# The causal attention of a two-part layer: from an iteration per batch to one slot loop over all 128 heads

## The chip, the cores and the metric

The kernel runs on one core of one Trainium2 chip, as one launch. The metric is device time in microseconds (us) of that core. Three runs of the kernel before gave 3972.05, 3980.94 and 3984.1 us; the median is 3980.94.

## What is computed

The input is x of 8 batches x 512 rows x 128 channels. The output is x plus an attention block plus a six-layer block, both on the layer-normed x. The change concerns the attention block alone:

```python
k, q, v = (split_heads(xn @ W + b) for W, b in ((Wk, bk), (Wq, bq), (Wv, bv)))   # 16 heads of 8 channels
att = einsum('bhtd,bhsd->bhts', q, k) / sqrt(8)
att = softmax(where(causal, att, -10000.0), axis=-1)
y = einsum('bhts,bhsd->bhtd', att, v)             # 512 x 512 a head, 8 x 16 = 128 heads
x = x + (merge_heads(y) @ Wp + bp) + six_layers(xn)
```

## The kernel before

Four stages follow each other: `layernorm_to_state`, `causal_attention` (L116 to L507), `layers` (six layers of windowed attention and a gated network, most of the time) and `finish`. Only `causal_attention` is changed.

The scores must be near float32, so q and k are each split into three bf16 parts (`split_parts`, L431: cast, subtract, cast, subtract, cast; L442 to L446, on VectorE). The parts go to DRAM (`scratch`, L221) and come back as `stacked` (L229), in which a head has 72 rows (8 channels by 9 pairs of parts), so that one bf16 matmul with 72 rows gives q times k.

Softmax is done in two passes over a head. The **row pass** (`pass_one`, L286) makes the lower triangle of the scores with the queries as output rows, 1280 columns in three PSUM banks' worth of tiles, with the mask added by a matmul with the identity (L280); VectorE takes the maximum of each row (`row_maxima`, L448, reductions L454). The maxima of 16 heads are negated, as a bf16 part and a rest (L480 to L484), turned by TensorE (L341), copied by ScalarE (L400), stored in DRAM (L234) and loaded (L236) as two further rows of `stacked`. The **key pass** (`pass_two`, L298) then makes the scores turned around with 74 rows, so that the maximum is already subtracted, and ScalarE takes the exponential of each bank (L393). `values` (L306, matmuls L313) multiplies four heads at once by v and a column of ones, in 32-column strips of the array; the result is copied (L404), turned (L329), divided by the sum (L490, L494), turned back (L364), copied (L408), projected (L368) and added to `x_rows` (L500).

The order is an iteration per batch: iteration i holds the projections of batch i, the row pass of batch i-1 and the key pass of batch i-2, head by head, for ten iterations. Inside one, the key part of head h-1 comes after the whole row part of head h; values of a group come after its fourth head; the last turn, the division, the turn back, the projection and the addition stand one behind the other at the iteration's end.

PSUM has eight banks: two for row scores (used in turn), three for key scores, one for values, and two (`MISC_A`, `MISC_B`) for all small uses. Every wait is written by hand as a count of a semaphore.

SP issues all DMAs. Per batch: 6 stores of parts of 384 KB, 4 loads of `stacked` of 576 KB, the store and the load of the maxima. GpSimd has one instruction in this stage, the fill of ones (L507).

Of the kernel before, what the change touches and what calls it, by code (L numbers as in the profile page):

```python
# [115 lines left out]
def causal_attention(nc, wk, bk, wq, bq, wv, bv, wp, bp, causal_masks, x_rows, state, ident, psum):  # L116

# [9 lines left out]
    SKEW = 1  # L127
    GH = 4
    VW = 32
    LANES = 8  # L130
    SCALE = float(D) ** -0.5

    MAX_BANKS, EXP_BANKS, VALUES, MISC_A, MISC_B = (0, 1), (2, 3, 4), 5, 6, 7
# [3 lines left out]
    with ExitStack() as ctx:  # L137
# [9 lines left out]
        masks = sb("att_masks", [P, 2, P], BF16)  # L147
        identb = sb("att_identb", [P, P], BF16)
        xs = sb("att_x", [P, N])
# [3 lines left out]
        v_rows = sb("att_v", [P, 2, NT, P])  # L153
        vx = sb("att_vx", [P, NT, H, VW])
        stacked = sb("att_stacked", [P, 2, 2, H, N], BF16)
        top = sb("att_top", [P, NT, H])
        low = sb("att_low", [P, NT, H])
        neg = sb("att_neg", [P, NT, 2, H], BF16)
        neg_t = sb("att_neg_t", [2 * H, N], BF16)
        probs_t = sb("att_probs_t", [P, LANES, NT * (NT + 1) // 2 * P])  # L160
        o_ext = sb("att_o_ext", [P, N])
# [5 lines left out]
        scratch_neg = nc.dram_tensor("att_scratch_neg", (2, 2 * H, N), BF16, kind="Internal").ap()  # L167

        loaded, consts, ones_set = sem("a_loaded"), sem("a_consts"), sem("a_ones")
        x_copied, q_raw, k_raw, v_raw = sem("a_x_copied"), sem("a_q_raw"), sem("a_k_raw"), sem("a_v_raw")  # L170
        q_biased, k_biased, v_ready, vx_ready = sem("a_q_biased"), sem("a_k_biased"), sem("a_v_ready"), sem("a_vx_ready")
# [7 lines left out]
        neg_stored, neg_in = sem("a_neg_stored"), sem("a_neg_in")  # L179
# [14 lines left out]
        def groups_at(slot):  # L194

            g, t = slot - SKEW - 5, slot - SKEW - 6
            g = g // GH if g >= 0 and g % GH == 0 else None
            t = t // GH if t >= 0 and t % GH == 0 else None
            return g, t
        SLOTS = H + SKEW + 3  # L200

# [3 lines left out]
        def _(sp):  # L205
            def row(v):
                return v.rearrange("(o c) -> o c", o=1).broadcast_to([P, P])
            for dst, src in ((w[:, 0], wq), (w[:, 1], wk), (w[:, 2], wv), (w[:, 3], wp),
                             (bias[:, 0:1], bq.rearrange("(c o) -> c o", o=1)), (bias[:, 1:2], bk.rearrange("(c o) -> c o", o=1)),
                             (bias_rows[:, 0], row(bv)), (bias_rows[:, 1], row(bp)),  # L210
                             (rest[:, 0, 0:2 * P], causal_masks.rearrange("p a k -> p (a k)"))):
                sp.dma_start(dst, src).then_inc(loaded, 16)

            def iteration(i, par, prep, pass1, pass2):
                if prep:
                    for j in range(2):
                        sp.wait_ge(split[j], i + 1)
                        dst = scratch[par, j].rearrange("p (a b) n -> p a b n", a=PARTS)
                        for a in range(PARTS):
                            src = parts[:, 0, a:a + 1].broadcast_to([P, PARTS, N]) if j == 0 else parts[:, 1]  # L220
                            sp.dma_start(dst[:, a], src).then_inc(stored[j], 16)  # L221
                    for j in range(2):
                        sp.wait_ge(stored[j], 48 * i + 48)
                    sp.wait_ge(ones_set, 1)
                    for c in range(2):
                        if pass2:
                            sp.wait_ge(key_scores, 48 * (i - 2) + 24 * (c + 1))
                        for j in range(2):
                            sp.dma_start(stacked[0:KR, par, j, 8 * c:8 * c + 8, :],  # L229
                                         scratch[par, j].rearrange("(h d) a n -> (d a) h n", d=D)[:, 8 * c:8 * c + 8]) \  # L230
                                .then_inc(stacked_in[c][par], 16)
# [10 lines left out]
        def _(pe):  # L242
# [3 lines left out]
            def iteration(i, par, prep, pass1, pass2):  # L246
# [98 lines left out]
                for s in range(SLOTS):  # L345
                    if s == 0 and prep:
                        prepare_qk()
# [1037 lines left out]
```

## Time and profile before

| | us |
|---|---|
| median of three runs | 3980.94 |
| the profiled execution | 3987.73 |
| its span in the trace | 3985.5 |
| TensorE (PE) busy in the span | 3656.4 |
| VectorE (DVE) busy | 2997.3 |
| GpSimd (POOL) busy | 2734.5 |
| ScalarE (ACT) busy | 2197.4 |

Times of events are counted from the span's start. Busy is the time in which an engine had an instruction running. In the rows further down, PEclk is the share of full clock that TensorE was granted, 1.0 for 2.4 GHz and 0.5 for 1.2 GHz; PEld is TensorE's loading of weights; SPq is the issue of a DMA by SyncE. A timeline row gives start and length in us, engine, line, operation, output and input, the shape of the first, how many instructions are merged, and in brackets how long the engine had been idle and what released it.

### The profile page before, as it was taken

What the parts mean: (1) busy time and instruction counts of PE and PEld (TensorE: products, weight loads), DVE (VectorE), ACT (ScalarE), POOL (GpSimd) and SP (SyncE); (2) the same over time, 40 slices, a digit from 0 to 9 for tenths busy, and PEclk for the clock granted to TensorE, in tenths of its full rate; (3) what the DMA queues carried; (4) which work ended last, traced back from release to release, by engine and by line L of the source; (5) the groups of instructions that cost most, each with busy time, mean ns of one, the idle gap of its engine ahead of it and who ended that gap; (6) DMA issues with size and microseconds to landing.
All of it is one profiled execution on the core that took longest, in us unless ns stands there. A gap on an engine that the chain in (4) does not pass through costs nothing. (4 is left out here: it accounts for less than half of the span.)

```text
span 3985.5 us, 120994 instructions
## 1 busy us (share of the span) xinstructions
PE 3656.4 (92%) x50144; PEld 2810.7 (71%) x50144; DVE 2997.3 (75%) x4973; ACT 2197.4 (55%) x4126; POOL 2734.5 (69%) x4049
## 2 busy tenths in 40 slices
PE   2787786999999999999999999999999999999997
PEld 1555555777777777777777777777777777777774
DVE  5655637887787878787887878887878778888872
ACT  0243453565656565565656565565656565665653
POOL 1000007988888888888888888888888887888880
PEclk7788988999999999999999999999999999999998
DMA  3322201000000000000000000000000000000000
GB/s 104 83 69 81 65 14 46 2 2 2 7 8 2 18 2 2 13 2 18 2 2 7 8 2 18 2 2 13 2 18 2 2 7 8 2 8 2 2 2 22
DMA packets 70703, 67.61 MB, mean 17 GB/s; under 512 B 5374, under 2 KB 65148, under 8 KB 70140
## 3 DMA queue, kind: packets, MB, share of 16 engines
q1 hardware_dynamic: 70156, 59.87, 5.4%
q8 instruction: 398, 6.52, 0.7%
q14 instruction: 149, 1.22, 0.1%
HBM read 38.63 MB, written 21.23 MB: 15 GB/s over the span
## 5 line engine op out<-in xcount | busy, mean ns | idle before, releaser
L1191 POOL TENSOR_TENSOR rot_a<-rot_a,rot_b 128x1024 f32<-128x1024 f32 x384 | 908.6, 2366 | 165.4 <-DVE rot_b L1051 165.4
L782 PEld LDWEIGHTS psum<-z_t,m_of 128*128 128x128 f32 x6144 | 714.8, 191 | 127.6 <-issue 127.6
L782 PE MATMUL psum<-z_t,m_of 128*128 128x128 f32 x6144 | 787.7, 281 | 0.0
L697 PE MATMUL psum<-wqk,xs 128*128 128x256 f32 x3072 | 756.0, 390 | 14.3 <-DMA wqk<-w_qkv 13.3
L1200 POOL TENSOR_TENSOR rot_a<-rot_a,rnorm 128x1024 f32<-128x1024 f32 x384 | 730.4, 1902 | 27.8 <-POOL rnorm L1221 0.4
L926 ACT COPY q_t<-psum 128x512 f32<-128x512 f32 x384 | 224.0, 583 | 849.6 <-PE psum L714 849.6
L697 PEld LDWEIGHTS psum<-wqk,xs 128*128 128x128 f32 x3072 | 575.1, 198 | 83.8 <-issue 13.5
L950 ACT COPY z_t<-psum 128x512 f32<-128x512 f32 x768 | 412.5, 589 | 316.2 <-PE psum L765 314.8
L714 PE MATMUL psum<-ident,rot_a 128*128 128x128 f32 x3072 | 433.6, 286 | 116.7 <-POOL rot_a L1200 116.7
L1051 DVE TENSOR_TENSOR rot_a<-psum,rotary_table 128x512 f32<-128x512 f32 x768 | 522.3, 680 | 22.5 <-ACT sq L918 18.6
L1051 DVE TENSOR_TENSOR rot_b<-psum,rotary_table 128x512 f32<-128x512 f32 x768 | 521.6, 679 | 0.0
L1069 DVE TENSOR_REDUCE score_max<-psum 128x8 f32<-128x512 f32 x384 | 265.4, 691 | 319.7 <-PE psum L750 318.5
L918 ACT ACTIVATE sq<-psum 128x512 f32<-128x512 f32 x768 | 448.0, 594 | 55.8 <-PE psum L697 37.4
L1061 DVE TENSOR_REDUCE norm_sums<-sq 128x16 f32<-128x1024 f32 x384 | 451.7, 1176 | 0.0
L714 PEld LDWEIGHTS psum<-ident,rot_a 128*128 128x128 f32 x3072 | 339.4, 144 | 155.9 <-POOL rot_a L1200 126.2
L765 PE MATMUL psum<-probs_t,rows_of 32*128 32x256 f32 x6144 | 440.0, 400 | 0.5 <-DVE probs L1078 0.5
L1251 POOL TENSOR_TENSOR probs<-probs,rden 128x512 f32<-128x512 f32 x384 | 400.3, 1043 | 21.8 <-DVE rden L1106 21.7
L1180 POOL TENSOR_TENSOR rotary_table<-rotary_base,scales 128x512 f32<-128x512 f32 x12 | 15.0, 1275 | 550.4 <-DMA scales<-k_scale 550.4
L765 PEld LDWEIGHTS psum<-probs_t,rows_of 32*128 32x128 f32 x6144 | 277.5, 184 | 161.0 <-issue 150.8
L281 PE MATMUL psum<-att_stacked 74*128 74x128 bf16 (+5 forms) x1792 | 282.4, 268 | 82.0 <-DVE att_top L454 68.4
L750 PE MATMUL psum<-k_t,q_t 64*32 64x64 f32 x24576 | 329.7, 224 | 0.0
L454 DVE TENSOR_REDUCE att_top<-psum 128x1 f32<-128x512 f32 (+3 forms) x512 | 216.6, 483 | 149.6 <-PE psum L281 148.9
(134 smaller groups left out, 5496.2 us busy)
## 6 DMA issues: line engine op xcount, KB each, us to landing
att_scratch<-att_parts SPq DMA_DIRECT2D x48, 384.0 KB, 3.3
att_stacked<-att_scratch SPq DMA_DIRECT2D x32, 576.0 KB
wqk<-w_qkv SPq DMA_DIRECT2D x24, 256.0 KB, 3.3
wvt<-w_vt SPq DMA_DIRECT2D x6, 512.0 KB, 4.3
wo<-w_o SPq DMA_DIRECT2D x6, 512.0 KB, 5.7
out<-x_rows SPq DMA_DIRECT2D x8, 256.0 KB, 3.0
w<-w SPq DMA_DIRECT2D x6, 341.0 KB
w<-w SPq DMA_DIRECT2D x12, 64.0 KB
```

Source lines behind the costliest of these rows:

```text
L697: last = pe.matmul(psum[:, RAW_A + half, i * 2 * P:(i + 1) * 2 * P], xs[:, u.n % 2, PAD + t * P:PAD + (t + 1) * P], wqk[:, u.pair].rearran ...
L714: last = pe.transpose(psum[:, (Q_BANK, K_BANK)[j], t * P:(t + 1) * P], src[:, t, j, :], ident[:])
L750: last = pe.matmul(psum[W * w:W * w + W, SCORE + h, t * GK:(t + 1) * GK], q_t[rows, u.two, q0:q0 + W], k_t[rows, u.two, q0:q0 + GK], start ...
L765: last = pe.matmul(psum[:, SHARED + w, 0:N // 2], rows_of[rows, u.n % 2, u.member, own, :], probs_t[rows, u.group % 2, 2 * u.member + own] ...
L782: last = pe.matmul(psum[:, OUT, u.member * P:(u.member + 1) * P], m_of[:, u.layer % 2, h, GROUP * second + i, :], z_t[:, u.two, 2 * i + h, :],
L918: act.square(sq[:, u.two, half * N:(half + 1) * N], psum[:, RAW_A + half, :]).then_inc(squared[half], 1)
L950: act.copy(z_t[:, u.two, :, i * W:(i + 2) * W].rearrange("p a (w q) -> p w a q", w=2), psum[:, SHARED + i:SHARED + i + 2, 0:N // 2].rearra ...
L1051: last = dve.tensor_tensor(dst.rearrange("p (a h d) -> p a h d", a=4, h=2), raw_v, tab.unsqueeze(2).broadcast_to([P, 4, 2, DH]), ALU.mult)
L1061: dve.tensor_reduce(sums[:, (u.g // 2) % 2, 16 * u.two:16 * u.two + 16], sq[:, u.two, :].rearrange("p (a d) -> p a d", d=DH), AX.X, ALU.ad ...
L1191: pool.tensor_tensor(a, a, b[:, :, ::-1, :], ALU.add).then_inc(rotated, 1)
L1200: pool.tensor_tensor(a, a, rnorm[:, (u.g // 2) % 4, 16 * u.two:16 * u.two + 16].unsqueeze(2) .broadcast_to([P, 16, DH]), ALU.mult).then_in ...
L1251: pool.tensor_tensor(p, p, rden[:, u.two, :].unsqueeze(2).broadcast_to([P, 8, GK]), ALU.mult) \
```

## The change

The ten iterations are replaced on every engine by one loop over slots, s from -20 to 149. Head g (0 to 127, across all batches) has its row scores and maxima in slot g, its key scores and exponentials in slot g+12. The three row banks and three key banks alternate: row part 0, key part 0, row part 1, key part 1, row part 2, key part 2, each waiting for the same bank's use one head earlier. Values of four heads are issued in four slots, one block of keys in each. Small uses share one bank, `MISC`, at most one a slot (`SLOT_OF`), each waiting for the reader of the one before. Maxima are turned for 8 heads at a time, in two halves a batch. Each engine does its small step at the start of a slot, ahead of its maxima or exponentials, for what TensorE issued at the end of the slot before.

Besides the order: the five steps of a split go from VectorE to GpSimd, which does its fill of ones behind the splits of batch 0; the store and load of the maxima go from SP to ScalarE's queue, the load one slot after the store; projections read `state` directly, without the copy L464; v's bias is added straight into `vx`, which is doubled, without the copy L460; `o_ext` and `neg_t` are doubled; the masks arrive in a tile of their own and are cast before bp is added to `x_rows`. The shapes of the score, value, turn and projection matmuls stay.

```diff
-    SKEW = 1
-    GH = 4
+    GH, GROUPS = 4, 4
     VW = 32
     LANES = 8
+    HALF = H // 2
     SCALE = float(D) ** -0.5
-    MAX_BANKS, EXP_BANKS, VALUES, MISC_A, MISC_B = (0, 1), (2, 3, 4), 5, 6, 7
+    TOTAL = B * H
+    KEY_LAG = 12
+    VALUE_LAG = KEY_LAG + GH
+    SLOT_OF = {"q": -20, "k": -19, "v": 3, "top": 9, "turn": VALUE_LAG + 6, "back": VALUE_LAG + 20, "out": VALUE_LAG + 21}
+    FIRST, LAST = SLOT_OF["q"], H * (B - 1) + SLOT_OF["out"] + 1
+    MAX_BANKS, EXP_BANKS, VALUES, MISC = (0, 1, 2), (3, 4, 5), 6, 7
...
-        def iterations(eng, iteration):
-            iteration(0, 0, True, False, False)
-            iteration(1, 1, True, True, False)
-            for i in range(2, B):
-                iteration(i, i % 2, True, True, True)
-            iteration(B, 0, False, True, True)
-            iteration(B + 1, 1, False, False, True)
...
+            def load_stacked(b, c):
+                if b is None:
+                    return
+                sp.wait_ge(stored[0], 48 * (b + 1))
+                sp.wait_ge(stored[1], 48 * (b + 1))
+                sp.wait_ge(ones_set, 1)
+                if b >= 2:
+                    sp.wait_ge(key_scores, 3 * (H * (b - 2) + HALF * (c + 1)))
+                for j in range(2):
+                    sp.dma_start(stacked[0:KR, b % 2, j, HALF * c:HALF * c + HALF, :],
+                                 scratch[b % 2, j].rearrange("(h d) a n -> (d a) h n", d=D)[:, HALF * c:HALF * c + HALF]) \
+                        .then_inc(stacked_in[c][b % 2], 16)
+            for s in range(FIRST, LAST):
+                store_parts(batch_at(s, SLOT_OF["q"] + 3), 0)
+                store_parts(batch_at(s, SLOT_OF["k"] + 7), 1)
+                load_stacked(batch_at(s, -8), 0)
+                load_stacked(batch_at(s, -5), 1)
...
+            def take_misc(s):
+                before = [use for use in MISC_USES if use[0] < s]
+                if before:
+                    pe.wait_ge(before[-1][1], before[-1][2])
...
+            def row_part(g, j):
+                if g is None:
+                    return
+                b, h = divmod(g, H)
+                if j == 0 and h % HALF == 0:
+                    pe.wait_ge(stacked_in[h // HALF][b % 2], 32 * (b // 2 + 1))
+                if g:
...
+            def key_part(g, j):
+                if g is None:
+                    return
+                b, h = divmod(g, H)
+                if j == 0 and h % HALF == 0:
+                    pe.wait_ge(neg_in[h // HALF], 16 * (b + 1))
+                if g:
...
+            def values(g, t):
+                if g is None:
+                    return
+                b = g // GROUPS
+                if t == 0:
+                    pe.wait_ge(key_exp, 3 * GH * (g + 1))
+                    if g % GROUPS == 0:
+                        pe.wait_ge(v_ready, b + 1)
+                    if g:
+                        pe.wait_ge(o_copied, g)
...
+            for s in range(FIRST, LAST):
+                turn_maxima(s, half_at(s, SLOT_OF["top"]))
+                for j in range(3):
+                    row_part(head_at(s, 0), j)
+                    key_part(head_at(s, KEY_LAG), j)
+                for t in range(NT):
+                    values(group_at(s, VALUE_LAG + t), t)
+                project_q(s, batch_at(s, SLOT_OF["q"]))
+                project_k(s, batch_at(s, SLOT_OF["k"]))
+                project_v(s, batch_at(s, SLOT_OF["v"]))
+                turn_output(s, group_at(s, SLOT_OF["turn"]))
+                turn_back(s, batch_at(s, SLOT_OF["back"]))
+                project_out(s, batch_at(s, SLOT_OF["out"]))
...
+            def copy_maxima(k):
+                if k is None:
+                    return
+                act.wait_ge(neg_turned, k + 1)
+                if k > 1:
+                    act.wait_ge(neg_stored, 16 * (k - 1))
+                act.copy(neg_t[:, k % 2, :], psum[0:2 * HALF, MISC, 0:N // 2].bitcast(BF16)).then_inc(neg_t_ready, 1)
+                b, c = divmod(k, 2)
+                act.wait_ge(neg_t_ready, k + 1)
+                act.dma_start(scratch_neg[b % 2, c], neg_t[:, c, :]).then_inc(neg_stored, 16)
+            def load_maxima(k):
+                if k is None:
+                    return
+                b, c = divmod(k, 2)
+                act.wait_ge(neg_stored, 16 * (k + 1))
+                act.dma_start(stacked[KR:KR + 2, b % 2, 0, HALF * c:HALF * c + HALF, :],
+                              scratch_neg[b % 2, c].rearrange("(a h) n -> a h n", a=2)).then_inc(neg_in[c], 16)
...
+            for s in range(FIRST, LAST + 1):
+                load_maxima(half_at(s, SLOT_OF["top"] + 1))
+                copy_maxima(half_at(s, SLOT_OF["top"]))
+                copy_output(group_at(s, VALUE_LAG + NT))
+                copy_turned_back(batch_at(s, SLOT_OF["back"] + 1))
+                add_bias(batch_at(s, SLOT_OF["q"] + 1), 0)
+                add_bias(batch_at(s, SLOT_OF["k"] + 1), 1)
+                for j in range(3):
+                    exps(head_at(s, KEY_LAG), j)
...
+            for s in range(FIRST, LAST + 1):
+                negate(half_at(s, HALF))
+                divide_output(group_at(s, SLOT_OF["turn"] + 1))
+                add_value_bias(batch_at(s, SLOT_OF["v"] + 1))
+                add_output(batch_at(s, SLOT_OF["out"] + 1))
+                for j in range(3):
+                    row_maxima(head_at(s, 0), j)
...
+            def split_parts(b, j):
+                pool.wait_ge((q_biased, k_biased)[j], b + 1)
+                if b:
+                    pool.wait_ge(stored[j], 48 * b)
+                done = 8 * b + 4 * j
+                pool.tensor_copy(parts[:, j, 0], f32s[:, j]).then_inc(split_step, 1)
+                pool.wait_ge(split_step, done + 1)
+                pool.tensor_tensor(rest[:, j], f32s[:, j], parts[:, j, 0], ALU.subtract).then_inc(split_step, 1)
...
+            for b in range(B):
+                for j in range(2):
+                    split_parts(b, j)
+                if b == 0:
+                    pool.wait_ge(split[0], 1)
+                    pool.wait_ge(split[1], 1)
+                    pool.memset(stacked[64:96, :, 1], 1.0).then_inc(ones_set, 1)
+                    pool.wait_ge(ones_set, 1)
```

## Rows read from the trace of the kernel before

**Rows 1.** Stretches: length, busy us of PE, PEld, DVE, ACT, POOL; PEclk, DMA share, GB/s

```profile
122.20:567.30 445.10, 354.69 (x3671) 248.97 (x3669) 250.18 (x612) 186.55 (x392) 0.00 (x0) 0.88 0.24 66
567.30:601.30 34.00, 28.99 (x322) 17.16 (x321) 3.17 (x10) 22.78 (x53) 0.00 (x0) 1.00 0.00 1
191.90:198.70 6.80, 4.83 (x30) 4.19 (x30) 6.49 (x14) 1.45 (x3) 0.00 (x0) 0.50 0.56 191
253.30:277.20 23.90, 21.27 (x140) 15.85 (x144) 14.59 (x33) 8.78 (x18) 0.00 (x0) 0.50 0.28 100
277.20:301.00 23.80, 19.84 (x256) 14.20 (x252) 14.36 (x36) 12.06 (x26) 0.00 (x0) 1.00 0.22 51
```

**Rows 2.** Timeline of TensorE at full clock

```profile
205.61 0.23 PE L281 MATMUL psum<-att_stacked 72*128 72x128 bf16 x1 [0.44 <-DVE att_top L454]
...
207.15 0.22 PE L281 MATMUL psum<-att_stacked 72*128 72x128 bf16 x1
207.81 0.23 PE L281 MATMUL psum<-att_stacked 72*128 72x128 bf16 x1 [0.44 <-DVE att_top L454]
...
208.88 2.36 PE L313 MATMUL psum<-att_probs_t,att_vx 128*32 128x512 f32 x32
211.17 0.34 PE L281 MATMUL psum<-att_stacked 72*128 72x384 bf16 x1
...
213.39 0.60 PE L329 MATMUL psum<-ident,att_o_ext 128*128 128x128 f32 x4
213.83 0.33 PE L281 MATMUL psum<-att_stacked 72*128 72x384 bf16 x1
```

**Rows 3.** Timelines of VectorE in row passes and ScalarE in the last key pass

```profile
97.44 1.73 DVE L454 TENSOR_REDUCE att_top<-psum 128x1 f32<-128x512 f32 x4 [0.48 <-PE psum L281]
...
583.79 5.14 ACT L393 ACTIVATE att_probs_t<-psum 128x512 f32<-128x512 f32 x12
```

**Rows 4.** Timeline of SyncE: DMA issues

```profile
476.07 22.98 SPq L229 DMA_DIRECT2D att_stacked<-att_scratch  x4
499.44 0.32 SPq L234 DMA_DIRECT2D att_scratch_neg<-att_neg_t  x1
507.11 0.23 SPq L236 DMA_DIRECT2D att_stacked<-att_scratch_neg  x1
...
560.00 0.31 SPq L234 DMA_DIRECT2D att_scratch_neg<-att_neg_t  x1
561.46 0.22 SPq L236 DMA_DIRECT2D att_stacked<-att_scratch_neg  x1
```

**Rows 5.** Timeline of VectorE, the first step of a split

```profile
83.25 0.41 DVE L442 CAST att_parts<-att_qk 128x512 bf16<-128x512 f32 x1
```

**Rows 6.** Groups of the page, GpSimd

```profile
L1251 POOL TENSOR_TENSOR probs<-probs,rden 128x512 f32<-128x512 f32 x384 | 400.3, 1043 | 21.8 <-DVE rden L1106 21.7
```

**Rows 7.** Timeline of the start of the attention

```profile
43.75 13.74 POOL L507 MEMSET att_stacked<- 32x16384 bf16 x1 [43.32 <-POOLq L53]
...
54.65 3.00 DVE L424 CAST att_masks<-att_rest 128x256 bf16<-128x256 f32 x1
57.57 0.21 DVE L425 CAST att_identb<-ident 128x128 bf16<-128x128 f32 x1
...
60.28 1.92 PE L259 MATMUL psum<-att_x,att_w 128*128 128x512 f32 x2
...
60.59 0.69 ACT L384 ACTIVATE att_qk<-psum,att_bias 128x512 f32<-128x512 f32 x1 [17.10 <-PE psum L258]
...
72.04 3.27 SPq L229 DMA_DIRECT2D att_stacked<-att_scratch  x4
...
80.85 0.50 PE L281 MATMUL psum<-att_stacked 72*128 72x384 bf16 x1 [9.27 <-DMA att_stacked<-att_scratch]
```

**Rows 8.** Timelines of TensorE and VectorE, end of the attention

```profile
593.71 2.36 PE L313 MATMUL psum<-att_probs_t,att_vx 128*32 128x512 f32 x32 [0.89 <-issue]
...
600.62 0.69 DVE L500 TENSOR_TENSOR x_rows<-psum,x_rows 128x512 f32<-128x512 f32 x1 [2.58 <-PE psum L368]
```

More of the change, by code:

```diff
@@ L239, in _, with store_parts @@
-            iterations(sp, iteration)
+            def store_parts(b, j):
+                if b is None:
+                    return
+                sp.wait_ge(split[j], b + 1)
+                if b >= 2:
+                    for c in range(2):
+                        sp.wait_ge(stacked_in[c][b % 2], 32 * (b // 2))
+                dst = scratch[b % 2, j].rearrange("p (a b) n -> p a b n", a=PARTS)
+                for a in range(PARTS):
+                    src = parts[:, 0, a:a + 1].broadcast_to([P, PARTS, N]) if j == 0 else parts[:, 1]
+                    sp.dma_start(dst[:, a], src).then_inc(stored[j], 16)
@@ new lines, in turn_back, with project_out @@
+            def turn_back(s, b):
+                if b is None:
+                    return
+                take_misc(s)
+                pe.wait_ge(o_ready, GROUPS * (b + 1))
+                for t in range(NT):
+                    last = pe.transpose(psum[:, MISC, t * P:(t + 1) * P], o_rows[:, t, :], ident[:])
+                last.then_inc(o_back, 1)
+            def project_out(s, b):
+                if b is None:
+                    return
+                pe.wait_ge(o_t_ready, b + 1)
+                for t in range(NT):
+                    last = pe.matmul(psum[:, MISC, t * P:(t + 1) * P], o_t[:, t * P:(t + 1) * P], w[:, 3],
+                                     start=True, stop=True)
+                last.then_inc(out_made, 1)
@@ new lines, in _ @@
+            for s in range(FIRST, LAST):
[3 more added lines that the diff above has]
+                    key_part(head_at(s, KEY_LAG), j)
+                for t in range(NT):
+                    values(group_at(s, VALUE_LAG + t), t)
[5 more added lines that the diff above has]
+                project_out(s, batch_at(s, SLOT_OF["out"]))
@@ L503, in _, with row_maxima, negate @@
-            iterations(dve, iteration)
+            def row_maxima(g, j):
+                if g is None:
+                    return
+                h = g % H
+                dve.wait_ge(row_scores, 3 * g + j + 1)
+                for t, c0 in ROW_USES[j]:
+                    last = dve.tensor_reduce(top[:, t, h:h + 1], psum[:, MAX_BANKS[j], c0:c0 + (t + 1) * P], AX.X, ALU.max)
+                last.then_inc(row_max, 1)
+            def negate(k):
+                if k is None:
+                    return
+                c = k % 2
+                dve.wait_ge(row_max, 3 * HALF * (k + 1))
+                if k > 1:
+                    dve.wait_ge(neg_turned, k - 1)
+                tops = top[:, :, HALF * c:HALF * c + HALF]
+                dve.tensor_scalar(neg[:, :, c, 0], tops, -1.0, None, ALU.mult).then_inc(neg_step, 1)
+                dve.wait_ge(neg_step, 2 * k + 1)
+                dve.tensor_tensor(low[:], tops, neg[:, :, c, 0], ALU.add).then_inc(neg_step, 1)
+                dve.wait_ge(neg_step, 2 * k + 2)
+                dve.tensor_scalar(neg[:, :, c, 1], low[:], -1.0, None, ALU.mult).then_inc(neg_ready, 1)
```

426 lines of the change are left out of this document (164 added, 262 removed).

## The prediction, made before the changed kernel was seen

> **What bounds the kernel now.** I read the busy time by stretch first, then the two timelines of TensorE and VectorE inside one stretch, then the queue of the DMAs. Only the causal attention changes; it runs from 43.7 us to 601.3 us of the span (the first stretch of [rows 1] starts in it, the second ends it), and the 3384 us behind it keep their code. Inside it, seven iterations that hold a row pass take 445.1 us, 63.6 us each, and the last, with key passes alone, 34.0 us [rows 1]. In the seven TensorE counts 354.7 us busy, VectorE 250.2, ScalarE 186.6 [rows 1]: no engine is full, so the order of the work sets the time. How TensorE's time is lost is seen in the timeline. Between 205.61 and 207.15 it issues the row scores of one head and the key scores of another without a gap, then stands until VectorE gives a bank back, and starts the next head at 207.81, 2.20 us after the last [rows 2]. VectorE meanwhile shows four maxima in 1.73 us and 0.48 us of waiting for scores [rows 3]: with two banks for the row scores each waits for the other. The remainder of an iteration is the chain at its end (values, turn, divide, turn back, project, add, then the next batch's projections), in which most engines wait.
>
> **The price of TensorE's work at full clock**, since the new loop gives every other engine a slot of slack:
> - Row and key scores of a head: 22 matmuls from 205.61 to one step past 207.15, 1.60 us [rows 2].
> - Values of four heads: 208.88 to 211.17, 2.29 us [rows 2], or 0.57 a head. They are now issued in four pieces in four slots. An estimate from the gaps beside them in the same timeline: going into these matmuls and coming out again costs 0.19 us more than staying among the others, and there are three more such pairs a group: 0.14 a slot.
> - Turning one group of four heads: 213.39 to 213.83 plus the step in, 0.5 us, 0.12 a slot [rows 2].
> - Once a batch: the q and k projections about 1.0 us each (one takes 1.92 at 1.2 GHz, in a row given with the start below), v and output about 0.9 each (twice the eight-column-block work of a turn), turning back 0.5, two turns of maxima 0.25 each: 4.8, 0.30 a slot.
>
> Together 1.60 + 0.57 + 0.14 + 0.12 + 0.30 = 2.73 us. I take 2.8, for waits of a few hundredths on semaphores. That is 44.8 us a batch where an iteration now takes 63.6.
>
> **What must hide under 2.8 us.** VectorE: 1.73 us of maxima [rows 3]; the other jobs come one a slot and none exceeds 0.7 us, so at most 2.4. The splits leave it, and so do the copies of x and v; costed at nothing on VectorE, since it is no bound. ScalarE: twelve exponentials took 5.14 us [rows 3], 1.28 a head; a copy of 0.6 or a bias of 0.7 in most slots gives at most 2.0; its two new DMAs a half, issued in 0.2 to 0.3 us each as on SP [rows 4], fit. A key bank is asked for again a whole slot later, so none of this reaches TensorE. GpSimd: ten instructions a batch. The trace has no cast of this shape on it; the bounds are VectorE's 0.41 [rows 5] and GpSimd's own 1.04 for 128x512 [rows 6], and I take 1.04 for all since that row is the engine's own: 10.4 us in 44.8. SP's queue: q's stores follow the split, k's stores about five microseconds later, the loads of a half wait for the keys two batches back. Loads of four took 8.8 us to the first score [rows 7] and have half a batch. If GpSimd were slower, a batch's splits would need over 30 us more before they mattered.
>
> Splits beside VectorE are the place where a rule speaks against the edit. The trace has a cast of 128x256 on VectorE that took 3.00 us, ended at 57.65, just after GpSimd's fill that ran from 43.75 to 57.49, and the next cast, of half the size, took 0.21 [rows 7]. The Trainium skill (SBUF — State Buffer, section "SBUF: two separate sides") says that some VectorE instructions and GpSimd's share one pair of ports, which one of them holds for a whole instruction. By that rule the three small steps of a negation could each wait for one split step, some 3 us sixteen times, and if a third of it came through the sum would be 16 us longer; by the rows VectorE has 1.0 us of slack in each slot and three banks, and I charge nothing.
>
> **The start.** Now q is biased at 61.28, and the first score starts at 80.85 [rows 7]. In the new kernel the fill comes later, so the slow cast shrinks by 2.7 us and the copy of x (0.6 us with its gap) is gone: q is biased at 58.0 and k, whose projection takes 1.92 [rows 7] and now waits for q's bias in the one bank, at 60.8. GpSimd splits q until 63.3 and k until 68.5, then fills (13.74 us [rows 7], now on the path) until 82.3. From the issue of the loads to the first score 8.8 us [rows 7]: slot 0 at 91.1, against 80.85. With the bounds for the splits it is 86 to 94.
>
> **The sum.** Slots 0 to 11 have row scores alone: VectorE 12 x 1.73 plus one addition and one negation, 22.1; TensorE, if it is at 1.2 GHz, 12 x 1.6 plus v, 21.2; with the handovers 24. Slot 12 at 115.1. Then 116 slots of 2.8: 324.8, to 439.9. I add 8.5 us for 17 us at 1.2 GHz, between a stretch of 6.8 and one of 23.9 that the present iterations show [rows 1]. Then 12 slots without row scores: 0.8 + 0.57 + 0.19 + 0.1 = 1.65 each against 1.28 on ScalarE, 19.8, to 468.2. The end is as now, from the values of the last group at 593.71 to 601.31, 7.6 [rows 8], plus 0.6 for the last exponential: the attention ends at 476.4. That is 124.9 us earlier. The profiled execution took 3987.7, so 3862.8; it lies 6.8 above the median of the runs shown, so **3856** as a median. What comes after is not delayed or helped: its first loads are issued at its own start.
>
> **The rivals.**
> - **ScalarE stands behind its own store.** One slot after it issued the store of the maxima, ScalarE waits for it to land before the load, with all exponentials behind it. Now such a store issued at 499.44, right behind four loads of 576 KB issued from 476.07 to 499.05, let its load go only at 507.11, 7.7 us later; one without such traffic needed 1.5 (560.00 to 561.46) [rows 4]. For: it still meets the same 16 engines, and k's part stores are issued near slot 1, where one of the two stores a batch goes. Against: the big loads are released by key scores in slots 3 and 11, between the maxima's slots 1 and 9. If each took 7.7, ScalarE would wait 5.4, TensorE lose 4.5 after its slack, 16 times, 72 us: 3928. If only the odd halves, 3892. The Trainium skill (DMA: Bandwidth & Descriptors, section "Issuing engines are not separate DMA queues") states that DMAs of all issuing engines end on the same 16 engines and interleave; by that rule moving the store to ScalarE's queue saves nothing by itself. No run shows yet whether two queues do. Chance 0.14.
> - **The slot keeps one handover.** If the wait of 0.44 that TensorE has in each head now [rows 2] stayed in another form, a slot would be 3.2 and the sum 46 us more: 3902. For: four engines must meet in each slot. Against: one head of slack in each of six banks. Chance 0.15.
> - **The clock: slower than before.** From 253.3 to 277.2 TensorE ran at 1.2 GHz although it had work nearly all the time (21.3 of 23.9 us), issuing 140 matmuls where the next 23.8 us at 2.4 GHz had 256 [rows 1]. It fell after the waits at an iteration's start. If the new loop, entered at 1.2 GHz after the row-only slots, stayed there, a slot would be 5.2: 116 x 2.4 is 278, less the 8.5 charged, some 4126. It turns into a loss once 52 of the 116 slots are at the low clock. For: that stretch. Against: elsewhere it came back within 6.8 us [rows 1], and the new loop has no wait of 3 us in it. Chance 0.04.
> - **It does not do what it says**, some wait in the order ties the slots to the old pace: about 3980. Chance 0.03.
>
> **The numbers.** The forecast has 0.64 with its own range 3822 to 3885 (slot 2.6 to 3.0, slot 0 at 86 to 94). The 8-in-10 range leaves out the clock rival and the last one and reaches the full first rival: 3822 to 3930. About 0.3%, 12 us, is what a measurement of this kernel can tell from no change. Faster 0.93, within it 0.02, slower 0.05.
>
> **What would show it.** In the profile of the changed kernel: slot 0's first scores near 91 us with GpSimd's fill just before; eight batches 44 to 46 us apart in steady state; TensorE at 0.97 to 1.0 of its clock there and its waits for VectorE's maxima near zero; ScalarE's wait for the DMA of the maxima a few tenths; the attention's end near 476. A period of 50 us or more, a wait of several microseconds on ScalarE's load of the maxima, or a clock of 0.5 inside the loop would each make the prediction wrong at a named term.

## The result, and the profile after

The changed kernel takes 3855.86 us (median of four runs, 3854.76 to 3857.11), the kernel before 3982.52 in the same comparison; the ratio is 0.9686, interval 0.9664 to 0.9709. The prediction was 3856, faster. The attention now ends at 467.7 us of the span (before: 601.3, the last of [rows 8]); what follows takes 3386.3 us instead of 3384.2.

Stretches of the changed kernel (length, busy us of PE, PEld, DVE, ACT, POOL, then PEclk, DMA share and GB/s): slots 0 to 11, the entry of the key scores, slots 13 to 126, the end, and a single batch out of the middle.

```profile
88.40:111.40 23.00, 21.67 (x147) 15.08 (x147) 21.02 (x53) 0.57 (x1) 0.00 (x0) 0.57 0.76 207
111.40:121.70 10.30, 4.56 (x27) 3.16 (x28) 1.88 (x6) 1.90 (x4) 0.00 (x0) 0.54 0.37 85
121.70:433.30 311.60, 311.10 (x3715) 217.44 (x3713) 225.17 (x566) 196.08 (x401) 49.44 (x60) 1.00 0.34 94
433.30:467.70 34.40, 29.95 (x332) 18.16 (x330) 6.30 (x20) 21.68 (x47) 0.00 (x0) 0.97 0.01 2
216.80:261.50 44.70, 44.70 (x533) 31.14 (x536) 31.94 (x82) 27.90 (x58) 8.23 (x10) 1.00 0.39 109
```

Against [rows 1], seven iterations of 63.6 us with TensorE busy for 354.7 of 445.1: a batch now takes 44.7 us, and TensorE is busy in 44.70 of 44.70, at full clock. The timeline of TensorE in two slots shows what takes the place of [rows 2]; no row of it has an idle time in brackets:

```profile
216.78 1.06 PE L336 MATMUL psum<-att_probs_t,att_vx 128*32 128x512 f32 x8
...
217.66 0.39 PE L358 MATMUL psum<-att_identb,att_neg 128*16 128x128 bf16 x4
...
217.98 0.34 PE L297 MATMUL psum<-att_stacked 72*128 72x384 bf16 x1
...
219.68 0.85 PE L336 MATMUL psum<-att_probs_t,att_vx 128*32 128x384 f32 x8
...
220.46 0.34 PE L297 MATMUL psum<-att_stacked 72*128 72x384 bf16 x1
```

216.78 to 217.66 is the first quarter of a group's values, 219.68 to 220.46 the second; between 217.98 and 219.68 a slot's row and key scores run through. The wait for a bank before each head is gone. Its price in [rows 2] is more than the 0.44 us in brackets, which count only from the end of the last matmul: from start to start the head comes 0.66 us after the matmul at 207.15, where the usual step is 0.06, so 0.60 us a head was lost.

The start, whose rows answer to [rows 7]:

```profile
48.96 0.29 DVE L470 CAST att_masks<-att_mask_rows 128x256 bf16<-128x256 f32 x1 [1.82 <-DMA att_mask_rows<-causal_masks]
...
53.87 2.04 PE L270 MATMUL psum<-state,att_w 128*128 128x512 f32 x2 [12.56 <-DVE x_rows L472]
56.01 0.69 ACT L403 ACTIVATE att_qk<-psum,att_bias 128x512 f32<-128x512 f32 x1 [13.87 <-PE psum L270]
...
56.77 0.61 POOL L551 CAST att_parts<-att_qk 128x512 bf16<-128x512 f32 x1 [56.33 <-ACT att_qk L403]
57.45 1.15 POOL L553 TENSOR_TENSOR att_rest<-att_qk,att_parts 128x512 f32<-128x512 f32 x1
...
65.69 13.74 POOL L567 MEMSET att_stacked<- 32x16384 bf16 x1
...
79.52 3.27 SPq L245 DMA_DIRECT2D att_stacked<-att_scratch  x4
...
88.40 0.50 PE L297 MATMUL psum<-att_stacked 72*128 72x384 bf16 x1 [23.86 <-DMA att_stacked<-att_scratch]
```

The cast of the masks takes 0.29 us where it took 3.00, GpSimd's cast and subtraction 0.61 and 1.15 us, and its fill, 13.74 us, now lies between the splits and the loads, so the first scores come at 88.40 instead of 80.85.

One wait is new. Before slot 12's key scores the maxima of the first half batch must be back. ScalarE and TensorE (and VectorE's next maxima) at that point:

```profile
105.63 0.57 ACT L413 COPY att_neg_t<-psum 16x512 bf16<-16x512 bf16 x1 [39.29 <-PE psum L358]
...
106.24 0.35 ACTq L416 DMA_DIRECT2D att_scratch_neg<-att_neg_t  x1
...
112.97 0.46 ACTq L424 DMA_DIRECT2D att_stacked<-att_scratch_neg  x1
...
117.14 0.29 PE L296 MATMUL psum<-att_masks,att_identb 128*128 128x128 bf16 x1 [5.95 <-DMA att_stacked<-att_scratch_neg]
...
118.53 0.76 DVE L482 TENSOR_REDUCE att_top<-psum 128x1 f32<-128x384 f32 x2 [6.47 <-PE psum L297]
```

The store issued at 106.24 lands after 6.7 us, the load issued at 112.97 after 4.2; four loads of 576 KB for batch 1 had been issued from 101.58 to 105.16. From batch 2 on such loads wait for key scores of two batches earlier; those of batch 1 wait for nothing of the kind (`if b >= 2` in `load_stacked`), and so they meet the first maxima. TensorE stood for 5.95 us. In the steady slots the same pair looks like this (the last row is ScalarE's next exponential, with its wait for the store):

```profile
130.47 0.31 ACTq L416 DMA_DIRECT2D att_scratch_neg<-att_neg_t  x1
...
131.90 0.24 ACTq L424 DMA_DIRECT2D att_stacked<-att_scratch_neg  x1
...
173.46 0.31 ACTq L416 DMA_DIRECT2D att_scratch_neg<-att_neg_t  x1
...
177.89 0.23 ACTq L424 DMA_DIRECT2D att_stacked<-att_scratch_neg  x1
178.17 2.70 ACT L451 ACTIVATE att_probs_t<-psum 128x512 f32<-128x512 f32 x6 [2.99 <-DMA att_scratch_neg<-att_neg_t]
```

### The profile page after: what moved, and what is told of

Its sections match the earlier page's. It is cut to its first block and busy times, and to the rows that moved or that the text cites. A ratio compares the mean times of both kernels' runs of the same rounds, so it can differ in the third digit from the quotient of the medians.

```text
span 3854.0 us, 121109 instructions
## 1 busy us (share of the span) xinstructions
PE 3611.4 (94%) x50176; PEld 2778.4 (72%) x50176; DVE 2957.3 (77%) x4901; ACT 2208.1 (57%) x4134; POOL 2799.9 (73%) x4129
## 5 line engine op out<-in xcount | busy, mean ns | idle before, releaser
L1159 DVE STREAM_TRANSPOSE probs_t<-probs 128x512 f32<-128x512 f32 x384 | 269.7, 702 | 74.3 <-POOL probs L1312 74.2
L811 PEld LDWEIGHTS psum<-k_t,q_t 64*32 64x32 f32 x24576 | 267.7, 105 | 80.8 <-issue 80.8
L1149 DVE TENSOR_REDUCE den<-probs 128x8 f32<-128x512 f32 x384 | 259.2, 675 | 45.4 <-ACT probs L1003 45.0
```

The lines of the kernel that those rows point to most:

```text
L811: last = pe.matmul(psum[W * w:W * w + W, SCORE + h, t * GK:(t + 1) * GK], q_t[rows, u.two, q0:q0 + W], k_t[rows, u.two, q0:q0 + GK], start ...
```

## The experiments

All were timed beside the kernel before. That kernel differed from comparison to comparison (3986.78, 3978.23, 3984.63 us), so each time is set against 0.9686 of the one beside it, which stands for the changed kernel there: 3861.6 for no_masks, two_banks_grouped, split_on_vector and values_at_once, 3853.3 for two_banks, three_banks_grouped, fill_first and hold_loads, 3859.5 for the others. The ratio to before is given with its interval. The intervals reach 9 to 15 us to each side, so a difference of two variants under some 15 us is not shown by the times alone. The stages behind the attention keep their code, yet took 3381 to 3391 us in the traces. The table therefore also gives the end of the attention in each trace (one execution), which leaves them out.

| kernel | time | against the changed kernel | end of the attention | against 467.7 |
|---|---|---|---|---|
| no_masks | 3808.75 | -53 | 420.2 | -47.5 |
| two_banks_grouped | 3939.25 | +78 | 551.3 | +83.5 |
| two_banks | 3877.03 | +24 | 487.0 | +19.3 |
| three_banks_grouped | 3855.64 | +2 | 466.5 | -1.2 |
| split_on_vector | 3879.62 | +18 | 494.3 | +26.5 |
| maxima_on_sync | 3851.18 | -8 | 463.1 | -4.7 |
| hold_loads | 3850.04 | -3 | 463.6 | -4.2 |
| values_at_once | 3844.87 | -17 | 453.8 | -14.0 |
| fill_first | 3852.89 | 0 | 465.5 | -2.2 |
| short_start | 3842.44 | -17 | 457.0 | -10.7 |
| three_together | 3826.56 | -33 | 442.6 | -25.1 |
| before_split_gpsimd | 3964.50 | (-20 against before) | 577.6 | (-23.8 against 601.3) |

### Is TensorE the bound of a slot?

```diff
-                        if on_mask:
-                            pe.matmul(dst, identb[:], mask, start=True, stop=True)
...
-                                       start=not on_mask, stop=True, skip_group_check=on_mask)
+                                       start=True, stop=True)
```

> Leaves out the eight mask matmuls of every slot (four in the row part, four in the key part), so the diagonal blocks are not masked. Theory (in the steady slots TensorE is busy without a gap and nothing else bounds them): 8 x 0.058 = 0.46 us less a slot over 116 slots, slots of about 2.33 us, 45 to 53 us less, 3803 to 3811. Rival (VectorE with its maxima and one small job is close behind, so a shorter TensorE slot only uncovers it): slots of 2.6 or more, less than 25 us gained, above 3830.

Measured: 3808.75 us, ratio 0.9547 (0.9525 to 0.9568), 53 us less. Slots 48 to 111 took 2.33 us on average in its trace, where the changed kernel took 2.75. 50 us of its middle:

```profile
200.00:250.00 50.00, 49.30 (x535) 30.31 (x533) 42.49 (x108) 34.70 (x77) 14.18 (x17) 1.00 0.50 149
```

VectorE is now busy for 85% of the time, and TensorE still for 49.30 of 50. The rival falls: the eight matmuls a slot that are gone are 0.46 us of TensorE (0.058 from start to start), and 0.42 of it came off the slot.

### What was TensorE's wait in the old order?

Three kernels: two banks in turn and row parts ahead of key parts (both as before), and each of the two alone.

```diff
-                if g:
-                    pe.wait_ge(row_max, 3 * (g - 1) + j + 1)
-                scores(h, b % 2, ROW_USES[j], MAX_BANKS[j], ...
+                if 3 * g + j >= 2:
+                    pe.wait_ge(row_max, 3 * g + j - 1)
+                scores(h, b % 2, ROW_USES[j], MAX_BANKS[(3 * g + j) % 2], ...
...
                 for j in range(3):
                     row_part(head_at(s, 0), j)
+                for j in range(3):
                     key_part(head_at(s, KEY_LAG), j)
```

> The changed kernel, but with two banks for the row scores used in turn and all row parts of a slot ahead of all key parts, as the kernel before had them; lags, small steps, splits unchanged. Theory (the gain inside a slot is that TensorE no longer hands a bank back and forth with VectorE): TensorE waits some 0.4 us a slot again, slots of about 3.2, 40 to 60 us more, 3896 to 3916. Rival (the gain is only in the chain at each iteration's end and in the higher clock): within 10 us of the changed kernel, below 3866.

> The changed kernel with two row banks used in turn, row and key parts still interleaved. If the third bank carries the 78 us of the last experiment: 60 us or more over the changed kernel. If the interleaving does: under 25 us. My theory: row part 2 waits for the maximum of part 0 in its own slot, which comes about 0.3 to 0.6 us late in slots with a small step on VectorE; 15 to 40 us more, 3877 to 3900.

> The changed kernel with three row banks, but all row parts of a slot ahead of its key parts. Theory (each bank is asked for again only one slot later, so the order inside a slot is free): within 6 us of the changed kernel. Rival (interleaving is what gives VectorE and ScalarE their turn): 15 us or more slower.

Measured: both together 3939.25, ratio 0.9874 (0.9855 to 0.9894), 78 us more; two banks alone 3877.03, ratio 0.9741 (0.9711 to 0.9770), 24 more; grouping alone 3855.64, ratio 0.9683 (0.9657 to 0.9709), no difference. Who waited for whom (total us, times, longest) with both, from 140 to 510 us:

```profile
ACT att_probs_t L452 <- PE psum L297: 174.1, 107, 3.0
...
PEld psum L297 <- DVE att_top L483: 75.7, 107, 0.9
PE psum L297 <- DVE att_top L483: 57.1, 107, 0.8
```

and in the changed kernel over 290 us of the same slots, where TensorE's matmuls do not appear in the list at all:

```profile
ACT att_probs_t L451 <- PE psum L297: 68.9, 66, 2.3
...
PEld psum L297 <- DVE att_top L482: 13.9, 26, 0.8
```

So neither alone is the cause of the old wait. With a bank per part, the order inside a slot is free; with two banks, the key parts between the row parts cover most of the time that VectorE needs for a bank. My expectation for the pair, 40 to 60, was too small, and slots 48 to 111 average 3.47 us, not 3.2. TensorE waits for VectorE once in every head, idle for 0.53 us on average (57.1 in 107) where I had taken 0.44; but the idle time is not the loss. From start to start the 107 matmuls that waited come 0.75 us after the one before them instead of 0.06, 0.69 us lost a head, and 2.75 plus 0.69 is 3.44.

### What do the splits' place and VectorE's load matter?

The splits back on VectorE, in the slots behind the biases, in the changed kernel; and, the other way, the splits alone on GpSimd in the kernel before.

```diff
+                split_parts(batch_at(s, SLOT_OF["q"] + 2), 0)
+                split_parts(batch_at(s, SLOT_OF["k"] + 2), 1)
                 for j in range(3):
                     row_maxima(head_at(s, 0), j)
```

> The changed kernel with the five steps of each split back on VectorE, in the slots after the biases; the fill of ones stays on GpSimd behind the first two splits. Theory (VectorE has a slack of about 0.8 us a slot on average but a split is 2.7 us in one slot, more than one head of bank slack covers): the two slots of the splits lengthen by 1 to 1.5 us each, seven times, less 3 us at the start: 8 to 18 us more, 3864 to 3874. Rival (the split's place is worth the 5.5 us that VectorE spends on it in every batch): 35 to 45 us more. Second rival (GpSimd's share of the port costs VectorE as much as it takes off): no difference within 5 us.

> The kernel before with one part of the change alone: the splits on GpSimd (behind its fill). Theory (in an iteration of the old order TensorE waits 3.0 us once for VectorE's split, and the rest of the split hides): 3 us in each of six iterations and about as much in the first, less some 5 us at the start, ratio to before 0.994 to 0.998. Rival (the splits are worth their 5.5 us of VectorE in all eight batches): ratio 0.989 or below. Rival (nothing): above 0.999.

Measured in the changed kernel: 3879.62, ratio 0.9725 (0.9703 to 0.9748), 18 more. VectorE around the second split of a pair, TensorE's wait behind it, and one batch:

```profile
173.38 0.42 DVE L541 CAST att_parts<-att_qk 128x512 bf16<-128x512 f32 x1
...
176.09 1.68 DVE L482 TENSOR_REDUCE att_top<-psum 128x1 f32<-128x512 f32 x4
...
176.92 0.48 PE L297 MATMUL psum<-att_stacked 72*128 72x384 bf16 x1 [2.15 <-DVE att_top L482]
...
183.03 0.69 DVE L482 TENSOR_REDUCE att_top<-psum 128x1 f32<-128x512 f32 x1 [2.82 <-PE psum L297]
```

```profile
215.00:260.00 45.00, 42.86 (x486) 29.18 (x479) 32.78 (x83) 24.94 (x52) 0.00 (x0) 0.96 0.38 106
```

The splits of 2.7 us stand before the maxima of slots 14 and 15, counted within a batch. From one slot's first maxima to the next's it takes 4.3, 4.8, 2.3 and 3.5 or 4.7 us from slot 13 on, where such splits stand (batches 1 to 5), against 3.4, 3.0, 3.1 and 1.7 in the changed kernel: 3.8 to 4.9 us a batch. Seven waits of TensorE for VectorE make 14.1 us, and its clock falls behind them (to 1.2 GHz from 176.8 to 183.6, at the end of the wait of 2.15 us shown; six stretches and 34 us in all), which it never does between 121 and 465 us of the changed kernel: the expectation had the stalls but not the clock. The 18 us are the upper end of the expected 8 to 18; the 3879.62 us and the 26.5 at the attention's end lie above what was expected.

In the kernel before: 3964.50, ratio 0.9947 (0.9926 to 0.9967), 20 us less, within what was expected, but not for the reason given. One of its iterations:

```profile
180.90:241.80 60.90, 48.96 (x524) 34.00 (x524) 31.68 (x81) 26.54 (x56) 8.23 (x10) 0.93 0.29 80
```

From the first addition of a batch to `x_rows` to the seventh it took 362.5 us for six iterations; the kernel before took 381.5, and 4.8 us more up to the first. An ordinary iteration is only 0.8 us shorter (61.3 to 60.5), which makes 5 of these 19. The other 14 come from the two iterations of 67.4 and 67.9 us and one of 62.9. The first two hold a stretch of 23.9 us at 1.2 GHz each, one of them that of [rows 1] from 253.3, and in this variant no iteration but the sixth has more than 10 us at that clock; the sixth has one of 20.5 us in both kernels, and is 60.6 us long in both. These are one trace of each kernel, and the kernel before is uneven: beside this variant it took 3974 us at a mean granted clock of 0.966 and 4001 at 0.958, and at 0.966 the variant took 3960 to 3963. At an equal clock 10 to 14 of the 20 us are left, so in the median the clock's part may be smaller than in the trace. That the splits on VectorE bring on the long stretches is not shown.

### Does the queue of the maxima matter?

```diff
+                pass_maxima(half_at(s, SLOT_OF["top"]))    # store, wait, load, all on sp
...
-                load_maxima(half_at(s, SLOT_OF["top"] + 1))
```

> The changed kernel with the store and load of the maxima issued by SyncE, one behind the other, instead of ScalarE. Theory (in the steady slots ScalarE has slack and the bulk loads are not under way when the maxima go, so the queue does not matter): within 5 us of the changed kernel, a few us less if the first maxima meet fewer loads. Rival (their own queue is what brought them from 7.7 us down to 1.5): 30 us or more slower.

> The changed kernel with the loads of batch 1 held until the first maxima have landed. Theory (the one stall of the new loop, 5.9 us of TensorE before slot 12's key scores, comes from the store and load of the first maxima going through the same 16 engines as 2.3 MB of loads for batch 1): the store lands in 1.5 to 2 us as in the later slots, the stall shrinks to under 1.5 us, 4 to 6 us less. Rival (the chain of negation, turn, copy, store and load is too long for the short first slots anyway): less than 2 us gained.

Measured: with SyncE 3851.18, ratio 0.9653 (0.9615 to 0.9690), 8 us less than the changed kernel but with intervals that overlap. SyncE's issues:

```profile
108.36 0.32 SPq L254 DMA_DIRECT2D att_scratch_neg<-att_neg_t  x1
111.89 0.22 SPq L256 DMA_DIRECT2D att_stacked<-att_scratch_neg  x1
...
127.15 0.33 SPq L254 DMA_DIRECT2D att_scratch_neg<-att_neg_t  x1
128.60 0.26 SPq L256 DMA_DIRECT2D att_stacked<-att_scratch_neg  x1
```

In the steady slots the store lands in 1.4 to 3.0 us on this queue (1.4 to 4.4 on ScalarE's; 7.4 to 8.0 for six of the eight stores of the kernel before). The rival falls: the separate queue is not what shortened it. What did is the time at which it goes: the old store without loads before it needed 1.5 as well [rows 4]. At the entry the first store lands in 3.5 us instead of 6.7, but this edit moves more than the queue: two of batch 1's four loads now stand behind the maxima in SyncE's order (issued at 112.22, the other two at 103.06). Held loads (`sp.wait_ge(neg_in[0], 16)` for batch 1) gave 3850.04, ratio 0.9672 (0.9648 to 0.9697), 3 less, also within the intervals; but its trace has the pair of DMAs 1.47 us apart instead of 6.73, and no wait of TensorE for the maxima is left:

```profile
107.07 0.34 ACTq L418 DMA_DIRECT2D att_scratch_neg<-att_neg_t  x1
108.54 0.46 ACTq L426 DMA_DIRECT2D att_stacked<-att_scratch_neg  x1
```

In the trace slot 12 is shorter by 6.3 us (4.0 instead of 10.3); at the attention's end 4.2 of it are left, and ScalarE waits 2.7 us for the second half's store instead. The rival of a chain too long for the short first slots falls: with the loads out of the way the same slots leave no wait.

### Can the start and the values be shorter?

```diff
-                    values(group_at(s, VALUE_LAG + t), t)
+                    values(group_at(s, VALUE_LAG + NT - 1), t)
```

> The values of a group are issued in one slot (the fourth) instead of one block of keys in each of four. Theory (TensorE-bound; each entry into and exit from the value matmuls costs 0.19 us, three pairs a group are saved; but three slots of four then have 1.6 to 2.1 us of TensorE work against VectorE's 1.73 to 2.4): TensorE's work per four slots falls from 11.2 to 10.6, VectorE gives back a part: 5 to 15 us less, 3841 to 3851. Rival (spreading them is what keeps VectorE and ScalarE fed): 10 us or more slower, above 3866.

> The changed kernel with GpSimd's fill of ones ahead of the splits instead of behind the first two. Theory (13.7 us of fill stand on the way to the first score; done first they overlap the loading of the constants, as in the kernel before, at the price of 2 to 3 us for the cast of the masks on VectorE): slot 0 at 77 to 79 us instead of 88.4, 9 to 12 us less. Rival (the later stall at slot 12 grows by as much, since the loads of batch 1 then meet the maxima all the same): less than 4 us gained.

> The changed kernel with a shorter start: only batch 0's half of the ones is filled ahead of the splits (6.9 us, done before the masks' cast needs the port), the other half behind them, and TensorE does not wait for the addition of bp to the rows, which it does not read. Theory (the full fill ahead of the splits gained only 1 us since the cast waited for it until 57 and the addition stood behind the cast): slot 0 at 70 to 76 us instead of 88.4, 10 to 16 us less, some of it lost again at slot 12. Rival (the loads or the maxima set the start anyway): less than 5 us gained.

Values in one slot: 3844.87, ratio 0.9639 (0.9619 to 0.9659), 17 less, beyond the 5 to 15 that I had expected; at the attention's end it is 14.0. VectorE gives nothing back: between 140 and 410 us no matmul waits for it. Its middle has TensorE at 95% instead of 100%, and that is one wait, for ScalarE, which stood behind its own store of the maxima, issued just behind the stores of the next batch's parts:

```profile
200.00:250.00 50.00, 47.66 (x586) 35.84 (x583) 35.14 (x89) 32.32 (x66) 10.26 (x13) 1.00 0.44 120
```

```profile
213.87 0.31 ACTq L416 DMA_DIRECT2D att_scratch_neg<-att_neg_t  x1
...
218.85 2.70 ACT L451 ACTIVATE att_probs_t<-psum 128x512 f32<-128x512 f32 x6 [3.27 <-DMA att_scratch_neg<-att_neg_t]
...
219.50 0.23 PE L296 MATMUL psum<-att_masks,att_identb 128*128 128x128 bf16 x1 [2.34 <-ACT att_probs_t L451]
```

This is the first rival of the prediction, in a steady slot. With the four blocks of values in one slot the other three slots are short, and less time lies between the store and the step that waits for it.

The fill first gained nothing clear: 3852.89, ratio 0.9679 (0.9654 to 0.9704), its first score at 87.2 instead of the expected 77 to 79. VectorE and GpSimd say why:

```profile
50.12 7.33 DVE L470 CAST att_masks<-att_mask_rows 128x256 bf16<-128x256 f32 x1 [1.82 <-DMA att_mask_rows<-causal_masks]
...
57.51 4.41 DVE L472 TENSOR_TENSOR x_rows<-x_rows,att_bias_rows 128x4096 f32<-128x4096 f32 x1
```

```profile
43.56 13.74 POOL L561 MEMSET att_stacked<- 32x16384 bf16 x1 [43.13 <-POOLq L53]
```

The cast lasted 7.33 us, to the end of the fill, and the addition of bp, which TensorE's first matmul waits for, stood behind it until 61.9. With half of the fill, and without that wait, slot 0 starts at 76.9 instead of 88.4, just above what was expected: 3842.44, ratio 0.9633 (0.9602 to 0.9664), 17 less (10.7 at the attention's end). TensorE then waits 6.6 us for the first maxima. The two edits were not tried apart.

```diff
+            pool.memset(stacked[64:96, 0, 1], 1.0).then_inc(ones_set, 1)
...
-                    pool.memset(stacked[64:96, :, 1], 1.0).then_inc(ones_set, 1)
+                    pool.memset(stacked[64:96, 1, 1], 1.0).then_inc(ones_set, 1)
...
-            pe.wait_ge(consts, 5)
+            pe.wait_ge(consts, 4)
```

> The short start, the held loads of batch 1 and the values of a group in one slot together. If they act in different places, as I think, their gains add: 13 + 5 + 17 = 35 us less than the changed kernel, 3815 to 3828. If the held loads only help because the start is late, or the reverse: 3830 to 3840.

Short start, held loads and values at once together: **3826.56 us**, ratio to before 0.9595 (0.9564 to 0.9626), 33 less than the changed kernel and the fastest here. The single differences are 17, 3 and 17, 37 in all, so they nearly add; at the attention's end they are 10.7, 4.2 and 14.0, 28.9 in all, and together 25.1. The entry of the key scores and slots 13 to 126 of it:

```profile
99.60:104.30 4.70, 4.70 (x26) 3.02 (x25) 1.91 (x6) 2.12 (x4) 0.00 (x0) 0.50 0.77 194
104.30:405.70 301.40, 294.69 (x3690) 223.69 (x3689) 222.32 (x565) 196.21 (x401) 49.77 (x60) 0.99 0.37 102
```

What is missing is again ScalarE behind its store. TensorE waits for its exponentials five times in these slots, 6.3 us in all, each time until 0.9 to 1.3 us after a store of the maxima had landed. The longest is followed by the one stretch at 1.2 GHz, from 204.1 to 210.9:

```profile
203.42 2.00 ACT L453 ACTIVATE att_probs_t<-psum 128x512 f32<-128x512 f32 x4 [3.70 <-DMA att_scratch_neg<-att_neg_t]
...
204.07 0.29 PE L298 MATMUL psum<-att_masks,att_identb 128*128 128x128 bf16 x1 [2.77 <-ACT att_probs_t L453]
```

So the next step would be a load of the maxima that no exponential stands behind, as maxima_on_sync has it; together with these three it was not tried.

## Why the prediction was right, point by point

| term | predicted | measured |
|---|---|---|
| slot 0 | 91.1 | 88.4 |
| slots 0 to 11 | 24 | 23.0 |
| entry of the key scores (slot 12), over a usual slot | 0 | 7.5 |
| a steady slot | 2.8 | 2.79 (44.7 a batch) |
| cost of 1.2 GHz from there on | 8.5 | 0 up to 465.7 |
| from slot 127's first maxima to the end | 30.8 | 34.4 |
| end of the attention | 476.4 | 467.7 |
| the stages behind it | 0 | +2.1 |

- **The bound** was right and is now shown: no_masks takes the slot down by what it takes off TensorE. The sum of TensorE's work from the old trace, 2.73 a slot, is 0.06 under the 2.79 of full batches; that all of slots 13 to 126 average 2.73 as well is chance, since some of them have less to do. The estimate of 0.19 us for going into the value matmuls and out again bore out: three pairs a group in 32 groups are 18 us, and in values_at_once the attention ends 14.0 us earlier although TensorE waits 3.5 us for ScalarE in it.
- **The start**: right in its parts. One term off was GpSimd's cast, taken at 1.04 us and measured at 0.61; its subtraction took 1.15. The two splits took 8.8 us instead of 10.5. The other was q's bias, done at 56.7 instead of 58.0. Together they put slot 0 2.7 us earlier. That the fill was put on the path by the change was right; it costs 11 to 17 us together with the wait for the addition, as short_start shows.
- **The clock**: I charged 8.5 us and it was 0. But for 97.1 to 100.5 TensorE ran at 1.2 GHz until 121.0 us, and not once again until 465.7, when it fell behind the waits of the last chain.
- **ScalarE behind its store**: I gave it 0.14 for all or the odd halves. It came true once, at the entry, and by another way than the rival's text. What the prediction had against it, that the big loads are released between the maxima's slots, holds from batch 2 on and not for the loads of batch 1, which were under way. The first slots have row scores only and most last 1.6 or 1.7 us instead of 2.8, which leaves less time for a late store; by themselves they would not have cost a wait, as hold_loads shows. In the steady slots ScalarE's longest wait for it was 3.0 us, once, hidden from TensorE. It stays hidden only while the slots are long enough: values_at_once and three_together have it in TensorE's time. The rule of the Trainium skill that it leaned on (DMA: Bandwidth & Descriptors, "Issuing engines are not separate DMA queues") agrees with maxima_on_sync and hold_loads: the queue changed little (1.4 to 3.0 us in steady slots on one, 1.4 to 4.4 on the other), the traffic at the moment of the store a lot (6.7 us against 1.45).
- **The shared port** cost little here. The subtraction in the negation took 0.65 us (0.19 in split_on_vector, where GpSimd had nothing to do), and ended as GpSimd's cast did:

```profile
216.01 0.61 POOL L559 CAST att_parts<-att_rest 128x512 bf16<-128x512 f32 x1
216.02 0.65 DVE L496 TENSOR_TENSOR att_low<-att_top,att_neg 128x32 f32<-128x32 f32 x1
```

  It lengthened no slot. The rule of the Trainium skill (SBUF — State Buffer, "SBUF: two separate sides") agrees with these rows, and mattered in a place where I had not looked, the start: fill_first's cast of 7.33 us, which ended with GpSimd's fill.
- **The handover rival** (3.2 us a slot) did not come. two_banks_grouped shows that it would have, at 3.47, had the banks and the order stayed. Its price was too low: I read the 0.44 in brackets as the loss, where the same rows give 0.60 from start to start, some 70 us in all instead of 46; two_banks_grouped took 78.
- **The end** took 3.6 us more than I added up. The last group's values start 2.2 us late, at 458.7, behind a wait of 1.15 us for ScalarE's copy, and from there to the end it takes 9.0 us, not 7.6.
- **How close it came** is partly luck. The errors one way are 2.7, 1.0, 8.5 and 7.6 (114 slots at 2.73 instead of 2.8), the other way 7.5, 3.6 and 2.1, and 0.4 lies outside the span; together the profiled execution came out 7.0 us under the 3862.8 of the sum, and the 6.8 by which I had gone from the old profiled execution to the old median made up for it, though the new profiled execution does not lie above its own median.

Undoing the banks and the order inside a slot gives back 78 of the 127 us. The rest, some 49, must be the chain at an iteration's end, the lower clock there and the splits, less the later start; no run takes that chain by itself, and I have not divided it further.

## What to carry to other kernels

Add up the bound engine's issue times from start to start in a stretch of the old trace where it does not wait. If every other engine has a whole step of slack in the new order, that sum is close to the new period (2.73 against 2.79 here). Price a wait the same way, from start to start: the idle time in brackets was 0.44 us where 0.60 was lost. Then look at both ends of the pipeline: while it fills, steps are shorter, and a condition that holds transfers apart later (here from batch 2 on) may not hold yet. Shorten the period again, and a wait that a full step had hidden comes out, as ScalarE's for its store did in values_at_once. A bank per use makes the order inside a step free; with fewer banks, order and count have to be judged together.

## What the runs showed of the hardware that was not expected

- A 128x256 cast on VectorE lasted 7.33 us while GpSimd filled an SBUF tile (fill_first), and 0.29 without (the changed kernel). The 4.4 us addition of two SBUF tiles on VectorE, which in the kernel before ran wholly beside the fill (50.3 to 54.7), was not slowed. But in short_start, while that addition ran (50.73 to 55.14), a cast of 128x512 on GpSimd issued at 53.94 took 1.68 us instead of 0.61.
- Splits of 2.7 us in front of VectorE's maxima were followed by stretches of some 3 to 10 us of TensorE at 1.2 GHz, in a loop where it was otherwise busy all the time at 2.4. At the end of one idle time of 2.15 us (split_on_vector) and of one of 2.77 us (three_together) the clock fell for 6.8 us; at the end of one of 2.34 us (values_at_once) it did not.
- Moving one engine's small work in the old order (before_split_gpsimd) gave 14 of 19 us in the iterations compared where the kernel before had more of 1.2 GHz (one trace of each; by the other executions the share may be smaller).
- A store of 16x512 bf16 to DRAM landed in 1.4 us with nothing before it, and in 6.7 us behind four loads of 576 KB (the changed kernel).
